# A pairwise-interaction tower: groups taken in couples, twelve fields picked and twenty-eight gathered, the row list in one load

**Profile.** One profiled execution on the slowest core, in us unless ns is written; L12 is line 12 of the kernel. 1 busy time (PEld: TensorE's weight loads), 2 busy tenths in 40 slices (PEclk: granted clock), 3 DMA queues, 4 the chain that ended last, 5 costly groups with the idle time before them and its releaser, 6 DMA issues.

```text
span 206.0 us, 3187 instructions
## 1 busy us (share of the span) xinstructions
PE 186.4 (90%) x1368; PEld 58.0 (28%) x1368; DVE 165.7 (80%) x168; ACT 14.7 (7%) x23; POOL 97.7 (47%) x101
## 2 busy tenths in 40 slices
PE   0077969999599999999999999999999999999995
PEld 0033313422233432223222222222322222223443
DVE  0399999999999999999987777878989888892500
ACT  2001000010000010100101011101100001001313
POOL 0478777777787777777777777700000000000000
PEclk9999978999999999999999999999999999999999
DMA  5999991001000000010010000000000000000000
GB/s 109 358 402 402 419 397 42 13 16 16 12 14 13 13 13 13 13 18 14 13 16 13 13 13 13 17 5 0 0 5 0 0 0 3 0 0 0 0 0 0
DMA packets 7949, 12.39 MB, mean 60 GB/s; under 512 B 3040, under 2 KB 6000, under 8 KB 7808
## 3 DMA queue, kind: packets, MB, share of 16 engines
q1 hardware_dynamic: 4432, 10.52, 13.7%
q0 software_dynamic: 3072, 1.58, 4.7%
q10 hardware_dynamic: 432, 0.10, 0.3%
HBM read 12.19 MB, written 0.00 MB: 59 GB/s over the span
## 4 chain that ended last, share of the span: by engine, by line
PE 84%; DVE 10%; DMA 4%; issue 1%; SPq 0%; ACT 0%; DVEq 0%
PE y_ps L421 31%; PE z_ps L444 25%; PE t_ps L403 10%; PE t_ps L391 9%; DVE hot L325 4%; DMA table<-hot_tables 4%; PE y_ps L458 3%; DVE low L337 3%; DVE rest L335 3%; PE y_ps L375 2%; PE y_ps L452 2%; PE t_ps L467 1%; DVE prod L357 1%; PE z_ps L436 0%; SPq L254 0%
## 5 line engine op out<-in xcount | busy, mean ns | idle before, releaser
L357 DVE TENSOR_TENSOR prod<-y_ps,xt 128x1024 f32<-128x1024 f32 x110 | 122.2, 1166 | 13.8 <-PE y_ps L421 11.3
L244 POOL DMA_INDIRECT x_rows<-rows,row x96 | 96.7, 1007 | 29.2 <-issue 29.0
L421 PE MATMUL y_ps<-xt,m_sb 32*128 32x512 f32 x420 | 71.0, 649 | 0.0
L444 PE MATMUL z_ps<-prod,sel 128*32 128x512 f32 x420 | 58.3, 604 | 0.0
L421 PEld LDWEIGHTS y_ps<-xt,m_sb 32*128 32x128 f32 x420 | 24.2, 185 | 40.5 <-issue 29.2
L325 DVE TENSOR_SCALAR hot<-hot_id,number 128x2048 bf16<-128x2048 int16 x36 | 25.8, 761 | 8.0 <-DMA hot_id<-hot_ids 7.5
L391 PE MATMUL t_ps<-hot,table 128*32 128x512 bf16 x144 | 15.8, 410 | 17.5 <-DVE low L337 17.5
L403 PE MATMUL t_ps<-z_t,w_sb 128*128 128x512 f32 x40 | 22.2, 642 | 0.0
L444 PEld LDWEIGHTS z_ps<-prod,sel 128*32 128x32 f32 x420 | 8.7, 108 | 41.6 <-issue 27.2
L391 PE MATMUL t_ps<-hot,rest 128*32 128x512 bf16 x144 | 15.6, 406 | 0.0
L391 PE MATMUL t_ps<-hot,low 128*32 128x512 bf16 x144 | 15.5, 402 | 0.0
(11 more groups left out here) (20 smaller groups left out, 32.0 us busy)
## 6 DMA issues: line engine op xcount, KB each, us to landing
hot_id<-hot_ids SPq DMA_DIRECT2D x4, 512.0 KB, 7.2
w_sb<-w SPq DMA_DIRECT2D x1, 1792.0 KB, 18.6
x_rows<-rows,row POOLq DMA_INDIRECT x96, 2.4
table<-hot_tables SPq DMA_DIRECT2D x2, 640.0 KB, 10.6
table<-hot_tables SPq DMA_DIRECT2D x2, 512.0 KB, 8.2
m_sb<-mats SPq DMA_DIRECT2D x1, 640.0 KB
m_sb<-mats SPq DMA_DIRECT2D x1, 576.0 KB
m_sb<-mats SPq DMA_DIRECT2D x1, 512.0 KB
```

Of the source, the lines that this page charges most:

```text
L244: pool.indirect_dma_start(out=x_rows[:, g, c, :], out_offset=None, in_=rows, in_offset=bass.IndirectOffsetOnAxis(ap=row[:, n:n + 1], axis= ...
L357: nc.vector.tensor_tensor(prod[:, k % PROD_UNITS, 2 * half:2 * half + w, :], y_ps[:, 2 * slot:2 * slot + w, :], xt[:, t, :].unsqueeze(1).t ...
L421: last = nc.tensor.matmul(y_ps[:, 2 * slot + s % 2, :], m_sb[rows, k, :], xt[rows, u, :], start=True, stop=True)
L444: last = nc.tensor.matmul(z_ps[s * DIM:(s + 1) * DIM, :], window, prod[:, k % PROD_UNITS, s, :], start=starts, stop=(k >= last_unit(b) - 1 ...
```

**Timings so far.**

| what | before |
|---|---|
| median of three runs | 208.48 us (206.97 to 209.49) |
| the profiled execution | 208.05 us, span 206.0 us |
| TensorE (PE) matmuls busy | 186.4 us, 90% |
| VectorE (DVE) busy | 165.7 us, 80% |
| GpSimd (POOL) busy | 97.7 us, 47% |
| ScalarE (ACT) busy | 14.7 us, 7% |
| chain that ended last | PE 84%, DVE 10%, DMA 4%, issue 1% |

**Computes.**

```python
e = jnp.stack([tbl_0[ids[:, 0]], ..., tbl_39[ids[:, 39]]], axis=1)     # (512, 40, 32)
iidx, jidx = jnp.triu_indices(40, k=1)
z = jnp.einsum('bpd,pde,bpe->bp', e[:, iidx, :], bilinear_matrices, e[:, jidx, :])   # (512, 780)
h = jnp.concatenate([z, dense_ctx], axis=1)                            # (512, 796)
h = jnp.maximum(h @ W_top1 + b_top1, 0.0)                              # 512 wide
h = jnp.maximum(h @ W_top2 + b_top2, 0.0)                              # 256 wide
y = h @ W_top3                                                         # (512, 1)
```

**Change tried.** The groups are taken in five couples, 2c and 2c+1. A group's own pairs and the couple's pairs with each other are put together in one inner unit a group, which has all four tiles; there are 50 units in place of 55, ten of them inner. An inner unit multiplies each tile by another mixture of the two groups' rows, which ScalarE copies together in six copies a group (60 in all, `MIX`). Three groups are picked (26 rounds) in place of four (36), and seven are gathered (112 indirect DMAs) in place of six (96). The row ids and the tables' first rows come in one load on the first queue, where there were two loads on two queues; the ids of the picked fields are laid out for all partitions in memory, where one row was broadcast. The first layer of the blocks 0 to 4 is done in three parts in place of two (20 steps as before). The first layer's weights share memory with the tables, and their load waits for the last pick.

```diff
 GROUPS = FIELDS // G
-UNITS = GROUPS * (GROUPS + 1) // 2
+COUPLES = GROUPS // 2
+UNITS = GROUPS * GROUPS // 2
 PER_BLOCK = DIM // G
...
 FIELD = [
-    [1, 3, 5, 9], [17, 19, 21, 23], [0, 2, 4, 7], [6, 8, 10, 13], [12, 15, 16, 20],
-    [18, 25, 27, 28], [22, 26, 32, 33], [11, 14, 30, 31], [35, 36, 24, 29], [38, 34, 37, 39],
+    [1, 3, 5, 9], [17, 19, 21, 23], [0, 2, 4, 7], [24, 29, 38, 39], [6, 8, 10, 13],
+    [12, 15, 16, 20], [18, 25, 27, 28], [22, 26, 32, 33], [11, 14, 30, 31], [35, 36, 34, 37],
 ]
-HOT_POS = [0, 1, 3, 5]
-HOT_ROWS = [8, 8, 10, 10]
+HOT_POS = [0, 1, 3]
+HOT_ROWS = [8, 8, 10]
 HOTS = len(HOT_POS)
...
-UNIT = [(t, u) for t in range(GROUPS) for u in range(t + 1)]
+UNIT = []
+for c in range(COUPLES):
+    UNIT += [(t, u) for t in (2 * c, 2 * c + 1) for u in range(2 * c)] + [(2 * c, 2 * c), (2 * c + 1, 2 * c + 1)]
+INNER_PLACE = [0, 1, 3, 2]
+MIX_RING = 2
+MIX = [(0, 0, P, True), (0, 0, DIM, False), (1, 0, 2 * DIM, False), (1, 2 * DIM, P, True),
+       (2, 0, P, False), (2, 3 * DIM, P, True)]
...
-PARTS = [(0, 3), (3, 5)]
-LATE_BLOCK = 5
+PARTS = [(0, 2), (2, 4), (4, 5)]
+LATE_BLOCK = PARTS[-1][1]
 L1_STEP = [(i, m, b) for i in range(len(PARTS)) for m in range(M1) for b in range(*PARTS[i])]
...
-    "hot": [-1, -1, -1, -1, -1, -1, -1, -1, -1, -1, -1, -1, -1, -1, -1, -1, 0, 1, 1, 1, 1, 2, 2, 3, 3, 3, 7, 7, 8, 8,
-        9, 9, 10, 11, 12, 13],
-    "l1": [26, 27, 28, 29, 30, 31, 32, 33, 34, 35, 36, 37, 42, 44, 45, 46, 47, 47, 48, 49],
-    "turn": [3, 10, 21, 28, 36, 45],
+    "hot": [-1, -1, -1, -1, -1, -1, -1, -1, -1, -1, -1, -1, -1, -1, -1, -1, -1, 0, 0, 0, 0, 1, 1, 1, 1, 1],
+    "l1": [13, 17, 17, 18, 18, 19, 23, 23, 32, 34, 35, 36, 37, 38, 39, 42, 46, 47, 48, 49],
+    "turn": [2, 7, 12, 18, 24, 32, 39],
+    "mix": [-1, -1, -1, -1, -1, -1, -1, 0, 0, 0, 0, 0, 1, 2, 2, 2, 3, 3, 5, 6, 6, 7, 7, 8, 10, 10, 10, 11, 12, 14, 15,
+        15, 15, 15, 16, 16, 24, 25, 25, 25, 26, 26, 28, 28, 28, 28, 29, 30, 42, 43, 44, 44, 45, 45, 46, 46, 46, 47,
+        48, 48],
 }
...
         steps.append(("unit", k))
-        steps += [("join", L1_STEP[n][1]) for n, after in enumerate(AFTER["l1"]) if after == k
-                  and L1_STEP[n][0] == 1 and L1_STEP[n][2] == PARTS[1][1] - 1]
+        steps += [("join", (i - 1) * M1 + m) for (i, m, b), after in zip(L1_STEP, AFTER["l1"])
+                  if after == k and i > 0 and b == PARTS[i][1] - 1]
     return steps
...
             return ctx.enter_context(nc.semaphore(name))
-        ids_sb = sb("ids_sb", [P, GATHERS * CHUNKS], I32)
-        first_row = sb("first_row", [P, GATHERS * CHUNKS], I32)
+        ids_sb = sb("ids_sb", [P, 2, GATHERS * CHUNKS], I32)
         row = sb("row", [P, GATHERS * CHUNKS], I32)
         x_rows = sb("x_rows", [P, GATHERS, CHUNKS, DIM])
-        xt = sb("xt", [P, GROUPS, BATCH])
+        xt = sb("xt", [P, GROUPS + 3 * 2 * MIX_RING, BATCH])
         m_sb = sb("m_sb", [P, UNITS, P])
...
         y = sb("y", [P, BT])
-        w1_sb = sb("w1_sb", [P, BLOCKS, N1])
         w2_sb = sb("w2_sb", [P, M1, N2])
...
         low = sb("low", [P, PIECE_RING, G, MAX_ROWS * DIM], BF16)
-        h1 = sb("h1", [P, M1, BATCH])
-        h2 = sb("h2", [P, M2, BATCH])
+        layer_cols = hot_id[:].rearrange("p o c -> p (o c)").bitcast(F32)
+        h1 = layer_cols[:, 0:M1 * BATCH].rearrange("p (m b) -> p m b", m=M1)
+        h2 = layer_cols[:, M1 * BATCH:(M1 + M2) * BATCH].rearrange("p (c b) -> p c b", c=M2)
+        weight_cols = table[:].rearrange("p o f c -> p (o f c)")
+        w1_sb = weight_cols[:, 0:BLOCKS * N1].rearrange("p (b n) -> p b n", b=BLOCKS)
         def upper(words):
...
         def _(pool):
-            pool.wait_ge(ids_in, 32)
-            nc.gpsimd.tensor_tensor(row[:], ids_sb[:], first_row[:], ALU.add).then_inc(row_done, 1)
+            pool.wait_ge(ids_in, 16)
+            nc.gpsimd.tensor_tensor(row[:], ids_sb[:, 0, :], ids_sb[:, 1, :], ALU.add).then_inc(row_done, 1)
             pool.wait_ge(row_done, 1)
...
             def load_hot_ids(o):
-                sp.dma_start(hot_id[:, o, :], hot_ids[o:o + 1, :].to_broadcast([P, G * BATCH])
-                             ).then_inc(hot_id_in[o], 16)
+                sp.dma_start(hot_id[:, o, :], hot_ids[:, o, :]).then_inc(hot_id_in[o], 16)
             def load_tables(o):
...
             sp.dma_start(b1_sb[:], b1).then_inc(head_in, 16)
+            sp.dma_start(b2_sb[:], b2).then_inc(head_in, 16)
+            sp.dma_start(w3_sb[:], w3).then_inc(head_in, 16)
+            sp.wait_ge(hot_used, len(ROUND))
             sp.dma_start(w1_sb[:], w1).then_inc(w1_in, 16)
             sp.dma_start(w2_sb[:], w2).then_inc(head_in, 16)
-            sp.dma_start(w3_sb[:], w3).then_inc(head_in, 16)
-            sp.dma_start(b2_sb[:], b2).then_inc(head_in, 16)
             sp.wait_ge(y_out, 1)
...
             act.dma_start(number[:], numbers).then_inc(number_in, 16)
-            act.dma_start(first_row[:], first_rows).then_inc(ids_in, 16)
             act.dma_start(sel[:], select).then_inc(sel_in, 16)
...
                     nc.scalar.activation(h1[:, m, :], t_ps[:], ACT.Identity, bias=b1_sb[:, m:m + 1]).then_inc(t_out, 1)
+                if what == "mix":
+                    g, n = divmod(k, len(MIX))
+                    s, p0, p1, own = MIX[n]
+                    if n == 0 and g >= 2 * MIX_RING:
+                        act.wait_ge(prod_done, 2 * UNIT.index((g - 2 * MIX_RING, g - 2 * MIX_RING)) + 2)
+                    if n == 0:
+                        x_there(act, g)
+                        x_there(act, g ^ 1)
+                    if n in (1, 5):
+                        act.wait_ge(mixed, k)
+                    nc.scalar.activation(xt[p0:p1, mix_slot(g, s), :], xt[p0:p1, g if own else g ^ 1, :],
+                                         ACT.Copy).then_inc(mixed, 1)
                 if what == "z":
...
                     dve.wait_ge(part_done, M1 + k + 1)
-                    nc.vector.tensor_tensor(h1[:, k, :], t_ps[:], h1[:, k, :], ALU.add).then_inc(joined, 1)
+                    if k >= M1:
+                        dve.wait_ge(joined, k - M1 + 1)
+                    nc.vector.tensor_tensor(h1[:, k % M1, :], t_ps[:], h1[:, k % M1, :], ALU.add).then_inc(joined, 1)
                 if what == "unit":
                     t, u = UNIT[k]
-                    if u == 0:
+                    if u == 0 and t >= 2:
                         x_there(dve, t)
+                    if u == t:
+                        dve.wait_ge(mixed, len(MIX) * (t + 1))
+                        x_there(dve, t ^ 1)
+                        third = mix_slot(t, 2)
+                        partners = [xt[:, mix_slot(t, 0):mix_slot(t, 0) + 2, :],
+                                    xt[:, t ^ 1:third + 1:third - (t ^ 1), :]]
+                    else:
+                        partners = [xt[:, t, :].unsqueeze(1).to_broadcast([P, 2, BATCH])] * 2
                     for half in range(2):
-                        w = min(2, tiles_in(k) - 2 * half)
                         slot = (2 * k + half) % Y_SLOTS
...
                             dve.wait_ge(sum_done, k - PROD_UNITS + 1)
-                        nc.vector.tensor_tensor(prod[:, k % PROD_UNITS, 2 * half:2 * half + w, :],
-                                                y_ps[:, 2 * slot:2 * slot + w, :],
-                                                xt[:, t, :].unsqueeze(1).to_broadcast([P, w, BATCH]),
+                        nc.vector.tensor_tensor(prod[:, k % PROD_UNITS, 2 * half:2 * half + 2, :],
+                                                y_ps[:, 2 * slot:2 * slot + 2, :], partners[half],
                                                 ALU.mult).then_inc(prod_done, 1)
+            dve.wait_ge(joined, M1 * (len(PARTS) - 1))
             for m in range(M1):
...
                         x_there(pe, t)
-                    for s in range(tiles_in(k)):
+                    for s in range(G):
                         half = 2 * k + s // 2
                         slot = half % Y_SLOTS
+                        place = INNER_PLACE[s] if t == u else s
                         if s % 2 == 0 and half >= Y_SLOTS:
...
                         rows = slice(s * DIM, (s + 1) * DIM)
-                        last = nc.tensor.matmul(y_ps[:, 2 * slot + s % 2, :], m_sb[rows, k, :], xt[rows, u, :],
+                        last = nc.tensor.matmul(y_ps[:, 2 * slot + place % 2, :], m_sb[rows, k, :], xt[rows, u, :],
                                                 start=True, stop=True)
-                        if s == 1 or s == tiles_in(k) - 1:
+                        if s % 2 == 1:
                             last.then_inc(y_done, 1)
...
         b, r = divmod(k, PER_BLOCK)
-        for s in range(tiles_in(k)):
+        for s in range(G):
             for jj in range(G):
...
                 if t == u and jj <= s:
+                    j = FIELD[t ^ 1][jj]
+                if t == u and jj == s and t % 2 == 1:
                     continue
...
     arrays = {
```

(56 more changed lines are left out.)

**Estimate beforehand.** The prediction took the gathers, not TensorE, to bound the second half: position 8 ready at 132 us, plus 24 us, plus 47.8 us gives a 204 us span, some 206 us of time, trimmed to 205.5 us for quicker late gathers; range 200 to 210.

**Outcome.** Faster: a run takes 3.0% less time than it did.

The changed kernel takes 201.81 us (median of four runs, 201.31 to 202.02), the kernel before 207.87 us beside it: a ratio of 0.9697, 95% interval 0.9628 to 0.9766, 6.1 us less. The profiled execution has a span of 199.8 us, 6.2 us under that of before. The forecast of 205.5 us (200 to 210) named the right side.

A forecast was written before the change was run, and what follows sets the result against it.

The forecast's parts named there:

- the same 47.8 us behind the last position: From the last position's beginning at 156 us to the end: the kernel before's 206.0 - 158.2 = 47.8 us.
- The gathers, off the path before, set the second half: GpSimd's gathers, ending near 134 us before without binding, become 112 issues taking 147 us and set the second half.
- the sum: Gathers to position 8 ready at 132 us, 24 us to 156 us, then 47.8 us: a span of 204 us.
- Position 8 is ready, with its rows landed and transposed, at 132 us: Eighth position's list issued at 130 us; with landing and transpose (0.7 us) ready at 132 us.
- 96 x 1.31 = 125.8 us: GpSimd's gather issues ahead of position 8: 96 intervals of 1.31 us, counted from a first gather at 4.5 us.
- 24 us of units and steps: Behind position 8's readiness: eight units with seven first-layer steps, about 24 us, so the last position begins at 156 us.
- The list in one load moves the first gather by 4 us: At the kernel's start: the row list comes with the first load, moving the first gather from 8.75 to about 4.5 us.
- Ten rounds are 13 us of TensorE: Picking on TensorE: ten rounds taken away at 3 x 15.8/36 = 1.3 us each, 13 us.
- without the gathers the span would be 188 us: By removed rounds and tiles alone, the last group could begin near 140 us and the span fall to 188 us.
- the 5 us of tiles: On TensorE: ten y and ten z tiles taken away, some 5 us.
- ScalarE's 60 copies fit in its idle time: On ScalarE: 60 copies of 0.6 us for the inner units should fit in its idle time.

**Why the prediction was right.**

The main cause of the measured outcome is where the first layer's steps stand against the gathers. With seven groups gathered, GpSimd's issues pace the kernel up to position 7 of the ten groups, which begins at 108.2 us, just as in the kernel before (108.1 us), although ten picking rounds and four units fewer lie ahead of it. In the waits of that stretch TensorE does eight first-layer steps, of which the kernel before has six behind position 7. Behind 108.2 us it has 25 first-layer instructions left in place of 37, 6.5 us less, and the kernel ends 6.2 us earlier in span. With those eight steps alone put behind the beginning of position 7, one after each of its next eight units, the kernel took 207.45 us in place of 201.81 us, where the kernel before took 208.0 us. Of these 5.6 us up to 1.7, an estimate, belong to a lower clock of TensorE behind a longer wait (0.57 granted from 110 to 114 us); the four of its ten runs with the higher mean clock took 205.8 to 206.4 us, which leaves at least 4.0 us to the steps. The picks that were taken away made room for the steps and bought no time by themselves: the kernel before with twelve fields picked and the one list took 208.23 against 208.03 us.

The forecast named the gathers, and in that it was right. That the gain would come from the steps done in the waits was not in it: it had both kernels end the same 47.8 us behind the last position.

Point by point:

- *The gathers, off the path before, set the second half.* Right up to position 7. Three of seven transposes wait for them (2.57, 1.41 and 0.29 us at the positions 5, 6 and 7). With half as many gathers, each bringing two copies of a row, the kernel took 196.90 us. At position 8, through which the sum ran, the gathers and the work tie: the rows landed at about 128.2 us, and VectorE's products ahead of it, almost without a pause from position 7 on, ended at 128.1 us. That the sum through these gathers came so near is partly luck.
- *Position 8 is ready, with its rows landed and transposed, at 132 us.* This is the term that was mis-sized most: it was 129.0 us (128.27 and 0.71 us of transpose), 3.0 of the 3.7 us between the forecast of 205.5 us and the 201.81 us measured. The first gather came at 3.57 us and not at 4.5 us, and the 96 intervals took 123.5 us and not 96 x 1.31 = 125.8 us. The mean of 1.31 us came from a kernel with 36 picking rounds. An issue that runs beside VectorE's masks and table splits took 0.94 to 1.97 us in the kernels profiled here, any other 0.94 or 0.95 us (but the first of each), and in the kernel before such masks go on to 73.5 us, in the changed one to 39 us. So the picks that were taken away quickened the gathers: in the kernel before with the one list the 96 issues went over 125.4 us, and with twelve fields picked as well the first 96 over 122.2 us.
- *From there 24 us of units and steps, then as much as the kernel before needs, 47.8 us.* Right: the first unit of the last position begins at 152.6 us, 23.6 us after 129.0 us, and the end is 47.2 us behind it.
- *The list in one load moves the first gather by 4 us.* In mechanism right, in worth not: it moved by 5.2 us against the kernel before. With the lists loaded apart again in the changed kernel the first gather moved by 3.1 us, the last by 1.7 us, and the kernel took 203.44 us. In the kernel before, whose gathers had slack, the one list alone changed nothing (207.88 against 207.93 us).
- *Ten rounds are 13 us of TensorE, and without the gathers the span would be 188 us.* Wrong by a factor of two in the rounds: 3 x 15.8/36 us adds the busy times of three groups of matmuls that overlap in time. In the kernel before one round starts 0.65 us after another, so ten are 6.5 us (the lines stand below). With the 5 us of tiles that is some 12 us off the 206.0 us of span, 194 us, and not 18. With half the gathers and no wait for them TensorE's busy time fell by 12.7 us (186.4 to 173.7) and the span by 11.0 us, to 195.0 us. The forecast went by the gathers, so this error did not reach it.
- *ScalarE's 60 copies fit in its idle time.* Right: 36.6 us of copies, and the list of waits of the changed kernel has no wait of VectorE for them.

A round in the kernel before, among its units, and the start of the next one. Each round is twelve matmuls, four for each of the three pieces:

```profile
57.55 0.40 PE L391 MATMUL t_ps<-hot,table 128*32 128x512 bf16 x4
57.77 0.40 PE L391 MATMUL t_ps<-hot,rest 128*32 128x512 bf16 x4
...
58.20 0.40 PE L391 MATMUL t_ps<-hot,table 128*32 128x512 bf16 x4
```

In one place of the changed kernel a wait costs more than its own length. TensorE stands still for 2.5 us while position 5 waits for its rows, and the granted clock is then 0.51 from 70 to 76 us, the lower of its two levels (1.2 in place of 2.4 GHz). These are the windows (busy time of the engines, granted clock, DMA), and then TensorE's timeline:

```profile
68.00:70.00 2.00, 0.00 (x0) 0.00 (x0) 1.79 (x2) 0.96 (x2) 1.39 (x3) 1.00 0.05 8
70.00:76.00 6.00, 5.79 (x14) 1.20 (x14) 3.55 (x4) 5.78 (x11) 4.48 (x6) 0.51 0.09 14
...
78.00:84.00 6.00, 6.00 (x46) 2.02 (x40) 5.94 (x6) 0.00 (x0) 4.48 (x6) 1.00 0.09 14
```

```profile
65.59 1.07 PE L490 MATMUL z_ps<-prod,sel 128*32 128x512 f32 x8
...
70.21 2.07 PE L468 MATMUL y_ps<-xt,m_sb 32*128 32x512 f32 x4 [2.49 <-DVE prod L403]
72.21 1.94 PE L490 MATMUL z_ps<-prod,sel 128*32 128x512 f32 x8
74.08 2.08 PE L449 MATMUL t_ps<-z_t,table 128*128 128x512 f32 x2
...
77.53 1.07 PE L490 MATMUL z_ps<-prod,sel 128*32 128x512 f32 x8
```

The same eight summing instructions take 1.07 us before the pause, 1.94 us behind it, and 1.07 us again at 77.5 us. With half the gathers there is no pause, and the clock is 1.00 from 60 to 90 us. The Trainium skill, "TensorE: Matmul & The Clock Gate", section "Part 1: The HAM clock gate", lists these two levels as its two states and gives the lower one as that of an idle engine; the trace agrees (0.51 behind the pause and 1.00 from 78 us on). The slow stretch hardly shows in the end, since position 6 still waits 1.41 us for its gathers behind it. That was read from the trace; no run kept TensorE busy in that pause.

What stays open: the couples were not run alone, so that the room ahead of position 7 is not divided between fewer units and fewer picking rounds; nor were the eight steps put early in the kernel before with twelve fields picked, which would tell whether the couples are needed at all. With sixteen fields picked and nearly all else of the change kept, the computation ended 1.8 us later than in the changed kernel. The ids laid out once per partition were not run alone either, nor the matrices' loads, which are nine in another order in the changed kernel and ten in the kernel before. Why an issue beside a mask takes longer is not shown; that the two go together is read from the traces.

**What to carry to other kernels.**

Where a queue of transfers paces a kernel, work that is taken off another engine ahead of a landing gives nothing by itself; it gives room, and the gain is what is moved into the room from behind the last landing. So compare the two kernels at the moments when a paced input is taken, and count the work that is left behind each. Price a chain of issues with the interval of the stretch in which it runs, and ask what the change does to that interval: here 96 of them took 123.5 us, where the mean of the kernel before gave 125.8 us, since fewer masks ran beside them. And price matmuls by the time from one start to the next: busy times of groups that overlap do not add up (here 6.5 us were taken for 13).

**What the runs showed of the hardware.**

- An indirect gather of 128 rows holds GpSimd for 0.94 us with 0.31 us to the next, whether a row has 128 bytes or, in the run with half the gathers, 256 bytes (median 0.944 and 0.946 us). Beside VectorE's masks and table splits it took longer, up to 1.56 us in the changed kernel and up to 1.97 us in the kernel before with twelve fields picked and one list. Beside a load that kept the DMA engines busy for a share of 0.71, from 40 to 50 us of the changed kernel, it took 0.94 us as ever. It lands 2.4 us after its issue in the median. The Trainium skill, "Perfetto Trace Analysis", section "DMA Instruction — SWDGE (GPSIMD)", says that such a slice ends when the descriptors are made and not when the data are there; the trace agrees, with 0.94 us of slice against 2.4 us to landing.
- The final store of 2 KB took 1.4 us to landing in five of the kernels profiled here and 2.2, 2.4 and 3.2 us in three others (half the gathers, twelve picked in the kernel before, sixteen picked), with the same instruction. Nothing in the traces says why.
- After TensorE had stood still for 2.5 us, in the changed kernel, its granted clock was 0.51 for the 6 us from 70 us on; after 1.35 us, in the run with eight steps late, 0.57 from 110 to 114 us. The same eight summing instructions took 1.94 us there in both, and 1.07 us at 1.00.
